# A loop over pairs of experts, written out as straight code

## The chip, the cores and the metric

The kernel runs on one core of one Trainium2 chip. Its time is the device time of one execution in microseconds, as the median of several runs. A core has five engines that run on their own and wait for each other through semaphores: TensorE (PE in the profile, its weight loads PEld), VectorE (DVE), ScalarE (ACT), GpSimd (POOL) and SyncE (SP, which here only issues DMAs). Each engine has a program of its own; a loop is a loop in each of the five programs.

## What is computed

A block of attention and a mixture of experts over 32 sequences of 512 rows of 256 features, in float32. The reference, cut to what matters for the change:

```python
h = layernorm(x) * (1 + ca) + sa
x = x + ga * attention(h)                      # one head, 512 x 512 per sequence
h = layernorm(x) * (1 + cb) + sb
scores = softmax(h @ gate_w.T).transpose(0, 2, 1)
topk_w, topk_idx = top_k(scores, 64)           # per sequence and expert, 16 experts
x_tok = take_along_axis(h, topk_idx)           # 64 rows of each sequence for each expert
hid = gelu(x_tok @ Wg.T) * (x_tok @ Wu.T)      # 256 -> 512
eo = (hid @ Wd.T) * topk_w                     # 512 -> 256
out = scatter_add(eo) + shared_expert(h)
x = x + gb * out
```

## The kernel before, in words

The kernel has two halves. The first (`phase_a`) goes over the 32 sequences: layer norm, attention, the second layer norm, the gate, the shared expert and the choice of rows. The second (`phase_b`) is the expert half: 16 experts (E) by 4 groups of rows (NG), 64 steps `step(e, p, g)`, with s = e * NG + g. A group is 512 gathered rows, that is 64 rows from each of 8 sequences.

Each engine's block defines its own `step`, and `phase_b(e, step)` calls it in the same order for every engine. Expert 0 and expert 15 are written out; experts 1 to 14 are a hardware loop, `e.Fori(0, 7)`, whose body is two experts, so eight steps, because the weights alternate between two buffers (`W[0]`, `W[1]`), which must be known when the program is built. In the loop the expert's number is a register: the counts that the engines wait for, the columns of the slot lists (`bass.ds(e, 1)`, L1339 and L1340) and the weights' addresses (`w_exp[m][e + 1]`, L364) are worked out from it as the program runs.

What one step holds, engine by engine:

- TensorE: gate and up projections of the group in four chunks (`e_gate_up`, matmuls through `mm3`, L374 to L376: each product is three matmuls, since a float32 operand is kept as a high and a low part); between the first two pairs of chunks the down projection of the group before (`e_down`); after the third chunk the eight transposes of the next group's rows (`rows_transposes`, L527), which wait for the gather of those rows. A chunk's matmuls wait for `emul_done`, the count of products that VectorE has made, so that its PSUM bank is free. The chunk 0 of a step needs the count s * KF - 1 (KF = 4), which is the third product of the step before.
- ScalarE: a gelu for each chunk (L844), the high part of the hidden rows (L848) and of the transposed rows, and a third of the next expert's weights in steps g = 1, 2, 3 (L839).
- VectorE: the product of gelu and up projection (L1261), the low parts (L1268, L864), and the weighing of the finished rows (`weigh`, L1240).
- GpSimd: copies the group's slots (L1339, L1340), gathers the next group's rows by four indirect DMAs (L1344), then adds the finished rows of the group before into the output by four more (L1397).
- SyncE: once per expert, in step g = 0, after the staging tile is free, three DMAs of 512 KB with the weights of the expert after (L362 to L364). It runs ahead of the others: these DMAs go out while the other engines are at the end of the expert before.

The order on each engine is the order in which the helpers are called; nothing reorders it.

Of the kernel before, what the change touches and what calls it, by code (L numbers as in the profile page):

```python
# [28 lines left out]
E, F = 16, 512  # L29
# [5 lines left out]
NG = B // GROUP  # L35
# [15 lines left out]
def block_kernel(nc, x, rot, scale, bias, gate_t, w_exp, w_sh, c, wmod, consts, out):  # L51
# [8 lines left out]
    with ExitStack() as ctx:  # L60
# [201 lines left out]
        def phase_b(e, step):  # L262
            for g in range(NG):
                step(0, 0, g, first=g == 0)
            with e.Fori(0, (E - 2) // 2) as ii:
                for j in (1, 2):
                    for g in range(NG):
                        step(ii * 2 + j, j % 2, g)
            for g in range(NG):
                step(E - 1, (E - 1) % 2, g, last=g == NG - 1)  # L270

# [20 lines left out]
        def _(sp):  # L292
# [65 lines left out]
            def step(e, p, g, first=False, last=False):  # L358

                if g == 0 and not (isinstance(e, int) and e == E - 1):  # L360
                    sp.wait_ge(w_hi, e * 3 + 6)
                    sp.wait_ge(w_lo, e * 3 + 6)  # L362
                    for m in range(3):
                        sp.dma_start(STAGE[:, m * WCOLS:(m + 1) * WCOLS], w_exp[m][e + 1]).then_inc(w_in, 16)  # L364

            phase_b(sp, step)
            sp.wait_ge(y_stored, 16 * B)


        @block.tensor  # L370
        def _(pe):
# [249 lines left out]
            def step(e, p, g, first=False, last=False):  # L621
# [32 lines left out]
                if last:  # L654
                    e_down(s, g, j, range(TT))

            phase_b(pe, step)


        @block.scalar  # L660
        def _(act):
# [171 lines left out]
            def step(e, p, g, first=False, last=False):  # L833
# [7 lines left out]
                for fc in range(KF):  # L841
# [6 lines left out]
                    act.copy(H[g % 2][:, HI, fc, :], HM[:, fc % 2, :]).then_inc(ehid_hi, 1)  # L848

            phase_b(act, step)  # L850


# [618 lines left out]
```

## Time and profile before

| what | value |
|---|---|
| median of three runs | 2411.32 us (2409.66 to 2412.2) |
| the profiled execution | 2410.56 us |
| its span, first to last instruction | 2408.7 us |
| granted TensorE clock, mean | 0.983 |
| TensorE busy (matmuls) | 2241.2 us, 93% |
| VectorE busy | 1654.7 us, 69% |
| GpSimd busy | 1474.0 us, 61% |
| ScalarE busy | 1158.2 us, 48% |

The expert half begins near 1215 us with its first steps overlapping the end of the first half; the loop's body starts on TensorE at about 1320 us and its last round ends at about 2314 us. "Busy" counts the work of an engine's data path; branches, register operations and waits are not busy, but they stand in the views by line under the names of the sequencers (PEldq, DVEq, ACTq, POOLq, SPq). In the chain of waits a row gives its start, its share of the chain in us, and what ran; "issue" is time in which an engine waited for nothing that the profile shows. DMA queue q8 and q14 are of kind "instruction": they bring the programs' code.

### The profile page before, as it was taken

The page shows a single profiled execution, that of the slowest core. Times are in us where ns is not written, and L with a number is a line of the kernel's source. Part 1 is how long each engine was busy: PE and PEld are TensorE (multiplying, and loading weights), DVE is VectorE, ACT ScalarE, POOL GpSimd, SP SyncE. Part 2 cuts the span into 40 slices and gives each one's busy share as a digit, 9 for nine tenths or more (in the row PEclk, how much of TensorE's full clock was granted, in tenths as well). Part 3 has the DMA queues.
Part 4 walks back from the last instruction along what each step waited for, and adds up shares of the span by engine and source line. Part 5 has one row for each costly group of instructions (what it writes and reads, how often), then busy time and mean ns, then how long its engine had stood idle before and what let it go on. Part 6 is the DMA issues. An engine that isn't in the chain of part 4 may idle for free.

```text
span 2408.7 us, 40231 instructions
## 1 busy us (share of the span) xinstructions
PE 2241.2 (93%) x13432; PEld 1958.7 (81%) x13432; DVE 1654.7 (69%) x3122; ACT 1158.2 (48%) x2138; POOL 1474.0 (61%) x1157
## 2 busy tenths in 40 slices
PE   4799999999989999999978999999999999999997
PEld 3688788788778888788866888888888888888886
DVE  5688888899988899999756555555555455555543
ACT  4567567567566566576533333333333333333332
POOL 2666766666756666666534666666666566665654
PEclk8899999999999999999998999999999999999999
DMA  2122122122121121121143434444434444443433
GB/s 99 49 77 74 57 77 75 58 76 74 57 77 67 58 74 68 66 75 67 61 116 73 77 71 85 89 83 88 85 60 89 81 88 88 84 77 70 87 62 44
DMA packets 83175, 179.65 MB, mean 75 GB/s; under 512 B 12288, under 2 KB 47264, under 8 KB 83040
## 3 DMA queue, kind: packets, MB, share of 16 engines
q0 software_dynamic: 49152, 67.14, 17.4%
q1 hardware_dynamic: 33888, 110.54, 13.3%
q8 instruction: 105, 1.72, 0.3%
q14 instruction: 30, 0.25, 0.0%
HBM read 110.29 MB, written 67.34 MB: 74 GB/s over the span
## 4 chain that ended last, share of the span: by engine, by line
PE 57%; POOL 20%; issue 11%; DVE 5%; ACT 3%; DMA 2%; SPq 1%; POOLq 0%; DVEq 0%; ACTq 0%
PE ps L374 17%; PE ps L375 17%; PE ps L376 17%; DVE stage L1049 3%; POOL x_rows L1353 3%; POOL v_f L1312 3%; POOL weights L1330 3%; POOL v_f L1318 2%; POOL hidden L1297 2%; PE ps L527 2%; PE ps L462 1%; POOL out_factor L1383 1%; POOL rstd L1306 1%; PE ps L415 1%; PE ps L437 1%
## 5 line engine op out<-in xcount | busy, mean ns | idle before, releaser
L374 PE MATMUL ps<-x_t,weights 128*128 128x512 f32 x1536 | 613.9, 400 | 24.1 <-DVE hidden_f L1261 14.7
L1397 POOL DMA_INDIRECT out<-x_rows,step_token x256 | 416.7, 1628 | 343.3 <-DVE x_rows L1240 273.1
L375 PE MATMUL ps<-x_t,weights 128*128 128x512 f32 x1536 | 602.8, 392 | 0.0
L376 PE MATMUL ps<-x_t,weights 128*128 128x512 f32 x1536 | 601.1, 391 | 0.0
L374 PE MATMUL ps<-weights,hidden 128*128 128x256 f32 x2048 | 584.0, 285 | 5.1 <-DVE hidden L1268 2.0
L375 PE MATMUL ps<-weights,hidden 128*128 128x256 f32 x2048 | 579.5, 283 | 0.0
L376 PE MATMUL ps<-weights,hidden 128*128 128x256 f32 x2048 | 579.4, 283 | 0.0
L1261 DVE TENSOR_TENSOR hidden_f<-gelu,ps 128x512 f32<-128x512 f32 x256 | 175.6, 686 | 382.2 <-ACT gelu L844 382.1
L844 ACT ACTIVATE gelu<-ps 128x512 f32<-128x512 f32 x256 | 152.4, 595 | 540.5 <-PE ps L376 540.4
L374 PEld LDWEIGHTS ps<-weights,hidden 128*128 128x128 f32 x2048 | 392.1, 191 | 15.8 <-issue 2.5
L375 PEld LDWEIGHTS ps<-weights,hidden 128*128 128x128 f32 x2048 | 392.2, 192 | 7.3
L376 PEld LDWEIGHTS ps<-weights,hidden 128*128 128x128 f32 x2048 | 392.1, 191 | 0.0
L374 PEld LDWEIGHTS ps<-x_t,weights 128*128 128x128 f32 x1536 | 290.9, 189 | 81.2 <-DVE hidden_f L1261 15.7
L376 PEld LDWEIGHTS ps<-x_t,weights 128*128 128x128 f32 x1536 | 290.0, 189 | 63.4
L375 PEld LDWEIGHTS ps<-x_t,weights 128*128 128x128 f32 x1536 | 291.2, 190 | 50.3
L1344 POOL DMA_INDIRECT x_rows<-h_rows,step_token x256 | 258.0, 1008 | 112.7 <-issue 59.5
L1268 DVE TENSOR_TENSOR hidden<-hidden_f,hidden 128x512 fp32r<-128x512 f32 x256 | 176.7, 690 | 128.9 <-ACT hidden L848 128.4
L848 ACT CAST hidden<-hidden_f 128x512 fp32r<-128x512 f32 x256 | 160.1, 625 | 190.1 <-DVE hidden_f L1261 190.1
L1330 POOL TENSOR_TENSOR weights<-k_f,weights 128x1024 fp32r<-128x1024 f32 x32 | 77.9, 2435 | 194.3 <-ACT weights L703 194.3
L726 ACT ACTIVATE gelu<-ps 128x512 f32<-128x512 f32 x128 | 76.6, 599 | 243.8 <-PE ps L376 243.5
L1297 POOL TENSOR_TENSOR hidden<-hidden_f,hidden 128x512 fp32r<-128x512 f32 x96 | 123.5, 1287 | 75.3 <-ACT hidden L731 75.2
L1371 POOL TENSOR_TENSOR y_rows<-y_rows,x_rows 128x1024 f32<-128x1024 f32 x32 | 76.8, 2399 | 128.0 <-DVE y_rows L1007 128.0
(161 smaller groups left out, 3843.1 us busy)
## 6 DMA issues: line engine op xcount, KB each, us to landing
x_rows<-in_x SPq DMA_DIRECT2D x32, 512.0 KB, 3.5
pairs<-mod_rows SPq DMA_DIRECT2D x32, 512.0 KB, 3.7
h_rows<-stage SPq DMA_DIRECT2D x32, 512.0 KB, 2.6
out<-y_rows SPq DMA_DIRECT2D x32, 512.0 KB, 2.7
value_mods<-value_rows SPq DMA_DIRECT2D x32, 384.0 KB, 3.4
stage<-in_wg SPq DMA_DIRECT2D x16, 512.0 KB, 3.6
stage<-in_wd SPq DMA_DIRECT2D x16, 512.0 KB, 6.6
stage<-in_wu SPq DMA_DIRECT2D x16, 512.0 KB, 5.2
```

Source lines behind the costliest of these rows:

```text
L374: pe.matmul(o, lhs(HI), rhs(HI), start=start, stop=False)
L375: pe.matmul(o, lhs(HI), rhs(LO), start=False, stop=False)
L376: return pe.matmul(o, lhs(LO), rhs(HI), start=False, stop=stop)
L844: act.activation(GEL[:, fc % 2, :], bank[:, 0:S], ACT.Gelu).then_inc(egelu_done, 1)
L848: act.copy(H[g % 2][:, HI, fc, :], HM[:, fc % 2, :]).then_inc(ehid_hi, 1)
L1261: dve.tensor_tensor(HM[:, fc % 2, :], GEL[:, fc % 2, :], bank[:, S:], ALU.mult).then_inc(emul_done, 1)
L1268: dve.tensor_tensor(H[g % 2][:, LO, fc, :], HM[:, fc % 2, :], H[g % 2][:, HI, fc, :].bitcast(F32), ALU.subtract).then_inc(ehid_lo, 1)
L1297: pool.tensor_tensor(HID[:, LO, fc, :], HM[:, fc % 2, :], HID[:, HI, fc, :].bitcast(F32), ALU.subtract).then_inc(hid_lo, 1)
L1330: pool.tensor_tensor(K_FLAT[:, LO, :], K_F[:, :, :].rearrange("p k s -> p (k s)"), K_FLAT[:, HI, :].bitcast(F32), ALU.subtract).then_inc(k ...
L1344: pool.indirect_dma_start(out=X[:, g % 2, t * D:(t + 1) * D], out_offset=None, in_=h2_dram, in_offset=bass.IndirectOffsetOnAxis(ap=ICUR[j] ...
L1371: pool.tensor_tensor(Y[:, :, :].rearrange("p t d -> p (t d)"), Y[:, :, :].rearrange("p t d -> p (t d)"), X1[:, p, :], ALU.add).then_inc(y_ ...
L1397: pool.indirect_dma_start(out=out_rows, out_offset=bass.IndirectOffsetOnAxis(ap=ICUR[g][:, t:t + 1], axis=0), in_=X1[:, g % 2, t * D:(t + ...
```

## The change

The loop over pairs of experts in `phase_b` becomes a Python loop over experts 1 to 14, which writes the steps one after the other into each engine's program. The expert's number, and all that is worked out from it, is a constant in each step; the buffer is `j % 2` as before. The first and the last expert are as they were, and no helper is changed.

```diff
         def phase_b(e, step):
             for g in range(NG):
                 step(0, 0, g, first=g == 0)
-            with e.Fori(0, (E - 2) // 2) as ii:
-                for j in (1, 2):
-                    for g in range(NG):
-                        step(ii * 2 + j, j % 2, g)
+            for j in range(1, E - 1):
+                for g in range(NG):
+                    step(j, j % 2, g)
             for g in range(NG):
                 step(E - 1, (E - 1) % 2, g, last=g == NG - 1)
```

## Rows read from the trace of the kernel before

**Rows 1.** The page: busy time of each engine, its share of the span.
```profile
PE 2241.2 (93%) x13432; PEld 1958.7 (81%) x13432; DVE 1654.7 (69%) x3122; ACT 1158.2 (48%) x2138; POOL 1474.0 (61%) x1157
```

**Rows 2.** Busy time by stretch: first half, loop, tail, inside one round.
```profile
core 0: us, PE busy (x) PEld busy (x) DVE busy (x) ACT busy (x) POOL busy (x), PEclk, DMA share, GB/s
...
1330.00:2320.00 990.00, 982.61 (x5794) 868.05 (x5793) 511.00 (x821) 355.57 (x600) 624.15 (x556) 1.00 0.43 81
...
1485.00:1600.00 115.00, 115.00 (x687) 102.20 (x686) 60.82 (x97) 42.42 (x71) 74.02 (x68) 1.00 0.44 84
```

**Rows 3.** The chain that ended last, transposes alone: start, us, what.
```profile
1442.86 0.87 PE ps L527 x8
1460.63 1.06 PE ps L527 x8
1480.60 0.87 PE ps L527 x8
...
1603.72 0.87 PE ps L527 x8
...
1622.46 0.87 PE ps L527 x8
...
2191.24 0.87 PE ps L527 x8
...
2314.36 0.87 PE ps L527 x8
...
2349.54 0.87 PE ps L527 x8
```

**Rows 4.** Waits of TensorE from 1330 to 2320 us: total, times, longest.
```profile
PE ps L374 <- DVE hidden_f L1261: 3.3, 2, 1.9
PE ps L374 <- issue: 3.0, 4, 1.0
PE ps L527 <- DMA x_rows<-h_rows,step_token: 1.1, 3, 0.5
```

**Rows 5.** First back-branch: timeline of TensorE, then the chain; last, the second back-branch's chain.
```profile
1464.06 0.39 PE L376 MATMUL ps<-x_t,weights 128*128 128x512 f32 x1
1466.36 0.49 PE L374 MATMUL ps<-x_t,weights 128*128 128x512 f32 x1 [1.92 <-DVE hidden_f L1261]
...
1466.93 0.39 PE L376 MATMUL ps<-x_t,weights 128*128 128x512 f32 x1
1467.16 0.39 PE L374 MATMUL ps<-x_t,weights 128*128 128x512 f32 x1
...
1464.48 0.61 ACT gelu L844
...
1465.11 0.70 DVE hidden_f L1261
1465.81 0.55 issue
...
1607.36 0.84 issue
```

**Rows 6.** Line L265, the loop: ns min/median/max, first and last start, on each sequencer.
```profile
L265 SPq COMPARE_BRANCH  x7: 40/45/55, 1382.0 to 2235.9; - x7
...
L265 POOLq COMPARE_BRANCH  x7: 40/53/53, 1460.7 to 2314.6; - x7
...
L265 PEldq COMPARE_BRANCH  x7: 83/3708/4686, 1461.0 to 2314.5; - x7
...
L265 ACTq COMPARE_BRANCH  x7: 40/45/45, 1465.9 to 2319.5; - x7
...
L265 DVEq COMPARE_BRANCH  x7: 50/56/63, 1466.6 to 2320.1; - x7
```

**Rows 7.** Gathers near 1888 and 1817 us (us to landing); issues of L364.
```profile
x_rows<-h_rows,step_token POOLq DMA_INDIRECT x4, 5.7
...
x_rows<-h_rows,step_token POOLq DMA_INDIRECT x4, 4.9
...
1879.21 1.08 SPq L364 DMA_DIRECT2D stage<-in_wu  x1
...
L364 SPq DMA_DIRECT2D stage<-in_wu x15: 382/833/3500, 1241.5 to 2234.9; - x15
```

**Rows 8.** DMA queues (packets, MB, share): whole span; 1500:1600; 1460:2320; 1143:1330.
```profile
q8 instruction: 105, 1.72, 0.3%
...
q8 instruction: 5, 0.08, 0.3%
...
q0 software_dynamic: 37184, 50.65, 36.8%
q1 hardware_dynamic: 4752, 17.30, 5.8%
q8 instruction: 54, 0.88, 0.4%
...
q14 instruction: 5, 0.04, 0.1%
```

## The prediction, made before the changed kernel ran

> **What bounds the kernel now.** I read the page first: TensorE is busy for 93% of the span, no other engine over 69% [rows 1]. Then the busy time by stretch, to see where in the span that holds. In the expert half (from about 1330 us) TensorE is busy 982.61 of 990 us at a granted clock of 1.00, and in a stretch of 115 us inside one round of the loop it is busy for all 115.00 us [rows 2]. So the stretch that the change touches is bound by TensorE's own matmuls, and what any edit of control code can give there is no more than the time in which TensorE doesn't run. The third view is the chain that ended last, of which I took the starts of the eight row transposes (L527), since there is one such group in each step of (expert, group of rows): they are a clock of the steps. After the last back-branch seven steps take 2314.36 - 2191.24 = 123.12 us, 17.59 us each; the two steps after the loop's end, which are straight code already, take 35.18 us, 17.59 each [rows 3]. So a step in straight code and one in the loop run at the same pace, and only the steps around a back-branch are longer: 2.4 us over two steps at the first one (1480.60 - 1442.86 = 37.74, against 35.18), and 1.2 us at the second (1622.46 - 1603.72 = 18.74) [rows 3].
>
> **The most that can be had.** Between the transposes at 1442.86 and those at 2191.24 lie 42 steps (43 groups, counted in that view). They take 748.38 us; 42 x 17.59 = 738.7 us. The excess is 9.7 us, and all six back-branches of the loop lie in this stretch (the seventh branch is the one that falls through). The waits of TensorE say how it divides: 6.3 us of idle before L374, six times (3.3 in two, 3.0 in four), and 1.1 us before L527, three times, for a gather that had not landed [rows 4]. The 2.3 us that are left are restarts: after an idle spell the first matmul stands behind its own weight load, and its start is 2.30 us after the one before it with 1.92 us called idle, where 0.23 us is the ordinary distance [rows 5]; the idle time counts from a matmul's modelled end (0.39 us after its start), which hides 0.16 us more of each.
>
> **What the change removes.** The five engines each lose seven compare-branches with the register work around them, and every wait count, semaphore count, slot column (`bass.ds(e, 1)`) and weight address in the 56 steps becomes a constant. On ScalarE, VectorE, GpSimd and SyncE the branch takes 40 to 63 ns [rows 6], and none of these engines is the bound: worth nothing on the path, and if it were not hidden it would be 6 x 0.06 = 0.4 us in all. TensorE's branch is another matter: its seven take 83 ns at the least, 3708 ns in the middle and 4686 ns at most [rows 6]. The 83 ns one is the last, at the loop's end, which is not taken, so the length belongs to the jump back. In the same row group the branch stands on the sequencer, which runs ahead of the array: the one at 1461.0 takes up to 4.7 us and the array still had matmuls to run until about 1464.4; so of each jump 3 us or so are hidden and 0.4 to 1.9 us are seen as idle. Straight code has no jump: this takes away 6.3 us of idle and 6 restarts of some 0.3 us, 8.1 to 8.2 us in all.
>
> The late gathers are the other 1.5 us (1.1 idle and three restarts). Each comes in the step in which SyncE fetches the next expert's weights (1.5 MB) while GpSimd's four gathers run. At the late one near 1888 us the gathers took 5.7 us to land (median of four), and the middle weight DMA took 1.08 us to issue; in the comparable step of the loop's other half, near 1817 us, 4.9 us, and TensorE didn't wait [rows 7]. In the row group of L364 the middle DMA's issue is 382 ns at the least and 833 ns in the middle, so about half of the fifteen are long ones [rows 7]. I can't read from the trace why; the addresses become constants, which could make the seven long issues like the short ones (1.5 us gone), or the long ones belong to the data and stay (nothing gone). I take half: 0.7 us, bounds 0 and 1.5.
>
> **What the change adds.** Code. In the loop TensorE's instructions are fetched again in each round anyway: 54 packets of the instruction queue q8 (16 KB each by the page's 1.72 MB in 105) in 860 us, and five in a quiet 100 us inside a round [rows 8], with TensorE never idle there [rows 2]. Straight code is that quiet stretch throughout: 985 us of loop at one block in 20 us are some 49 blocks, fewer than the loop fetches now. Cost: 0, hidden by the sequencer's lead over the array; if the cover is gone, a block costs what a jump costs, 8.2 / 6 = 1.4 us. The other four engines fetch nothing in the loop: no packet of q14 in 860 us, where five came in the 187 us of straight code before it [rows 8]. At that pace the 985 us will take some 26 blocks of 8 KB that are not fetched now. The nearest row for their price is the same compare-branch that misses, 3.7 us on the sequencer [rows 6]; below, nothing, since straight code before and after the loop ran on these engines, and the two straight steps after it took 17.59 us like the rest [rows 3]. I take 0: code that lies ahead in order is fetched ahead, as q8 does in the quiet stretch. In bandwidth both together are 1 MB in a millisecond, 1 GB/s beside the 81 of this stretch [rows 2]. The work itself (matmuls, evictions, gathers, scatters) is unchanged, in the same order on each queue; no wait is added.
>
> **Sum.** 8.2 us from six jumps and 0.7 us from the gathers: 8.9 us. The profiled execution took 2410.56 us (span 2408.7); the median of the three runs is 2411.32, 0.76 above it. 2411.32 - 8.9 = 2402.4 us, with bounds of 2401.6 (9.7) and 2403.1 (8.2).
>
> **Rivals.**
> The first: the branch is cheap and TensorE's idle time at the back-branch is a wait for data, which straight code keeps. For it: the chain at the first back-branch goes through a gelu (0.61 us) and the product behind it (0.70 us) [rows 5], and four engines branch in 0.06 us; TensorE's 3.7 us could be its sequencer standing behind a full queue. Then the jumps are worth 6 x 0.06 us, and the time is 2411.0, no change. Against it: at the second back-branch the chain holds nothing but 0.84 us of "issue" [rows 5]; the matmul at L374 waits there for the product of the third chunk of the step before (`emul_done` at s * KF - 1), and the product in the chain is that of the fourth; and the same line starts a step inside the round without any idle time [rows 2]. A rule of the Trainium skill speaks for this rival: "Advanced Engine Details and Errata", section Control Flow Timing, puts a compare-and-branch at about 108 ns. By that figure alone six of them would be 0.65 us and the time about 2410.7; the rows of the four other engines are half of it, the middle one of TensorE is thirty times as long, and here the row decides. Chance 0.06.
>
> The second, on the other side: the instruction blocks of the other four engines come late in straight code. Place: GpSimd ahead of the gathers, which in the steps with weight DMAs land with nothing to spare [rows 4, 7], or VectorE's split of the hidden rows, for which the down-projection waits. Price: up to 3.7 us for each of some 26 blocks, 96 us if none is covered; at the 1.4 us that a jump now costs the array, 36 us, and 2411.3 - 9.7 + 36 = 2438. It decides from the third uncovered block on (3 x 3.7 is more than the 9.7 us to be had). Against it: the straight steps after the loop keep the pace [rows 3], though their code had been fetched long before they ran, since q14 moved nothing in those 860 us [rows 8]; what speaks more is that q8 keeps ahead of the engine that eats code fastest. Chance 0.08.
>
> The third: the weight DMAs, issued at constant addresses, collide with the gathers in all fourteen experts and not in three. Each costs 0.4 us of idle and a restart, 0.5 us; 14 x 0.5 = 7 us in place of 1.5. The gain falls to 9.7 - 7 = 2.7 us: 2408.6. Chance 0.04. With it goes a smaller one, a microsecond or three lost at odd places through the changed timing of the queues: 2403 to 2406.5, chance 0.04.
>
> The fourth: the constants never reach the machine code as such and the program is the same work with the same stops: 2411.3. The diff makes a Python loop over integers that all the helpers test for, so 0.02.
>
> **How the numbers follow.** Forecast 0.76, the rivals 0.06, 0.08, 0.04 (and 0.04 for the smaller one) and 0.02. A measurement of this kernel can tell about 0.2% from no change, 4.8 us. Faster by more than that (under 2406.5): 0.76 + 0.04 = 0.80. Within: 0.06 + 0.04 + 0.02 = 0.12. Slower: 0.08. The range starts at 2400, the 9.7 us with a run as far under the median as the lowest one shown (1.7 us), and reaches to 2409, so that it takes in the third rival and leaves out the first, the second and the fourth.
>
> **What would show it.** In the changed kernel's trace: no compare-branch in the expert half; no idle time of TensorE at L374 between the steps; the starts of the L527 groups 17.59 us apart for all 56 steps, with up to three exceptions of 0.5 us; some 49 blocks of q8 and some 20 to 30 of q14 in the former loop's time. The last step of the loop then ends 9 us earlier and nothing moves behind it. Wrong: idle spells of TensorE that repeat every 20 us (q8), gaps on GpSimd or VectorE next to a q14 packet with L527 or L374 waiting behind them, or a gather wait before L527 in each expert.

## The result

| | before | after |
|---|---|---|
| median | 2410.51 us (6 runs, 2408.7 to 2412.2) | 2399.28 us (6 runs, 2397.77 to 2400.28) |
| profiled execution | 2410.56 us | 2400.28 us |
| span | 2408.7 us | 2398.5 us |
| idle before L374 / L527 in the loop's time | 6.3 / 1.1 us | none |
| blocks of code, whole span (q8 / q14) | 105 / 30 | 91 / 45 |

The ratio is 0.9955 (95% interval 0.9944 to 0.9966): 11.2 us faster in the medians, 10.3 us between the two profiled executions. The direction and the mechanism of the jumps are those of the forecast; the time lies 3.1 us under the forecast of 2402.4 and 0.7 us under the range.

Line numbers of the changed kernel are one lower behind `phase_b` (L526 answers to L527, L373 to L374, L363 to L364). Busy time hardly moved, as the work is the same; this is the first line of the page's busy times, to be read against [rows 1]:

```profile
PE 2237.0 (93%) x13432; PEld 1957.9 (82%) x13432; DVE 1654.2 (69%) x3122; ACT 1157.9 (48%) x2138; POOL 1474.2 (61%) x1157
```

Busy time by stretch, the row that answers to 1330:2320 in [rows 2] (columns as there):

```profile
1330.00:2310.00 980.00, 980.00 (x5793) 868.33 (x5792) 510.24 (x822) 355.24 (x600) 624.15 (x556) 1.00 0.44 81
```

TensorE is busy for all of the 980 us where it had missed 7.4 in 990. The view of TensorE's waits, which held three rows in [rows 4], is empty for this stretch. The chain that ended last, transposes alone, as in [rows 3]:

```profile
1442.33 0.87 PE ps L526 x8
1459.93 0.87 PE ps L526 x8
1477.51 0.87 PE ps L526 x8
...
1600.65 0.87 PE ps L526 x8
1618.23 0.87 PE ps L526 x8
...
2181.13 0.87 PE ps L526 x8
...
2304.25 0.88 PE ps L526 x8
...
2339.43 0.88 PE ps L526 x8
```

The steps around the first back-branch take 35.18 us where they took 37.74, the one around the second 17.58 where it took 18.74, and the 42 steps from 1442.33 to 2181.13 take 738.80 us against 748.38. That is 9.6 us of the 10.3 between the profiled executions. Another 0.5 us was there before the loop began (the same group of transposes stands at 1442.33 and at 1442.86) and 0.1 behind it.

DMA queues from 1320 to 2310 us, the queues that bring code (packets, MB, share of the engines), against [rows 8]:

```profile
q8 instruction: 47, 0.77, 0.3%
q14 instruction: 19, 0.16, 0.1%
```

The straight code is there: 47 blocks for TensorE in 990 us where the loop had fetched 54 in 860 us, and 19 blocks for the other four engines, which had fetched none in those 860 us.

### The profile page after: what moved, and what is told of

Same layout as the page of the kernel before. It is cut to its first block, busy times and chain, and to the rows that moved or that the text cites. A ratio compares the mean times of both kernels' runs of the same rounds, so it can differ in the third digit from the quotient of the medians.

```text
span 2398.5 us, 38497 instructions
## 1 busy us (share of the span) xinstructions
PE 2237.0 (93%) x13432; PEld 1957.9 (82%) x13432; DVE 1654.2 (69%) x3122; ACT 1157.9 (48%) x2138; POOL 1474.2 (61%) x1157
## 4 chain that ended last, share of the span: by engine, by line
PE 59%; POOL 19%; issue 11%; DVE 6%; ACT 3%; DMA 2%; SPq 1%; POOLq 0%; DVEq 0%; ACTq 0%
PE ps L373 17%; PE ps L374 17%; PE ps L375 17%; DVE stage L1048 3%; POOL x_rows L1352 3%; POOL v_f L1311 3%; POOL weights L1329 3%; POOL v_f L1317 2%; POOL hidden L1296 2%; PE ps L526 2%; PE ps L461 1%; POOL out_factor L1382 1%; POOL rstd L1305 1%; PE ps L414 1%; PE ps L436 1%
## 5 line engine op out<-in xcount | busy, mean ns | idle before, releaser
L373 PE MATMUL ps<-x_t,weights 128*128 128x512 f32 x1536 | 612.4, 399 | 18.8 <-DVE hidden_f L1260 12.0
L374 PE MATMUL ps<-x_t,weights 128*128 128x512 f32 x1536 | 602.2, 392 | 0.0
L373 PE MATMUL ps<-weights,hidden 128*128 128x256 f32 x2048 | 584.0, 285 | 5.6 <-DVE hidden L1267 2.3
L374 PE MATMUL ps<-weights,hidden 128*128 128x256 f32 x2048 | 579.4, 283 | 0.0
L373 PEld LDWEIGHTS ps<-weights,hidden 128*128 128x128 f32 x2048 | 391.9, 191 | 16.5 <-issue 2.9
L374 PEld LDWEIGHTS ps<-weights,hidden 128*128 128x128 f32 x2048 | 392.2, 191 | 7.3
L373 PEld LDWEIGHTS ps<-x_t,weights 128*128 128x128 f32 x1536 | 290.4, 189 | 73.5 <-DVE hidden_f L1260 12.2
L374 PEld LDWEIGHTS ps<-x_t,weights 128*128 128x128 f32 x1536 | 290.8, 189 | 50.5
```

The lines of the kernel that those rows point to most:

```text
L373: pe.matmul(o, lhs(HI), rhs(HI), start=start, stop=False)
L374: pe.matmul(o, lhs(HI), rhs(LO), start=False, stop=False)
```

## The experiments

Two theories were set against each other. J: TensorE's jump back finds its target no longer held, waits for the code, and the array runs dry. K: the idle time is a wait for data, or for the loops and register work of the other engines. Beside them stood the question that the prediction left open, why three gathers were late.

**TensorE's loop alone, and all the others alone.** Two kernels cut the change in half by engine:

```diff
-        def phase_b(e, step):
+        def phase_b(e, step, straight=False):
...
+            if straight:
+                for j in range(1, E - 1): ...
+            else:
                 with e.Fori(0, (E - 2) // 2) as ii: ...
...
-            phase_b(pe, step)
+            phase_b(pe, step, straight=True)      # first kernel; the second: act, dve, pool and sp
```

> Only TensorE's expert half is written out; the four other engines keep the loop. Theory J (TensorE's own jump back, whose target has to be fetched): the six idle spells before L374 go, the late gathers may stay. 2410.5 - 8.2 = 2402.3 us with the gathers as late as before, 2400.8 if they go too. Rival K (the idle time is a wait for the loops and the register work of the other engines): within 1 us of the kernel before, 2410, and idle time before L374 stays.

> The other half of the same cut: the four other engines are written out, TensorE keeps its loop. Theory J: six jumps of 3.3 to 4.7 us on TensorE's sequencer stay, with 6.3 us of idle and their restarts; only the late gathers (1.5 us) can go: 2409 to 2410.5 us. Rival K: the idle time goes, 2400 to 2402 us.

Measured: with TensorE alone written out 2396.91 us, ratio 0.9952 (0.9938 to 0.9965), beside 2408.28 us of the kernel before on that chip, so 11.4 us, more than the 8.2 to 9.7 that J had put down; with the four others written out 2409.22 us, ratio 1.0007 (0.9998 to 1.0016). The whole effect is TensorE's loop. Waits of TensorE in the loop's time, first kernel (total, times, longest):

```profile
PE ps L532 <- DMA x_rows<-h_rows,step_token: 0.2, 1, 0.2
```

The same view of the second kernel:

```profile
PE ps L379 <- issue: 4.6, 5, 1.2
PE ps L379 <- DVE hidden_f L1266: 1.4, 1, 1.4
PE ps L532 <- DMA x_rows<-h_rows,step_token: 0.8, 1, 0.8
```

and its loop's branch on TensorE (the view by line: ns min/median/max, first and last start):

```profile
L270 PEldq COMPARE_BRANCH  x7: 76/3698/4147, 1458.3 to 2310.7; - x7
```

With 6.0 us of idle in six spells before L379 the loop on TensorE costs what it cost in the kernel before, though no other engine loops. K has fallen. (One spell is put down to VectorE's product L1266; that engine has no loop left in this kernel, and the spell stands behind TensorE's jump like the others.) The jump's 3.7 us is on the sequencer; the array sees 1.0 us of it on average.

**The price of a jump.** A round of four experts, so two jumps back in place of six:

```diff
-            with e.Fori(0, (E - 2) // 2) as ii:
-                for j in (1, 2):
+            with e.Fori(0, (E - 2) // 4) as ii:
+                for j in (1, 2, 3, 4):
                     for g in range(NG):
-                        step(ii * 2 + j, j % 2, g)
+                        step(ii * 4 + j, j % 2, g)
+            for j in range(E - 3, E - 1):
+                for g in range(NG):
+                    step(j, j % 2, g)
```

> A round of four experts on every engine: three rounds, so two jumps back in place of six, and experts 13 and 14 written out. Theory J (a price for each jump): 2399.3 + 2 x 1.4 = 2402.1 us, up to 0.7 us more with late gathers. Rival (the loop costs by its being there: entry, exit, register work in each step): the cost stays with the steps that loop, 48 of 56, so 2399.3 + 11.2 x 48 / 56 = 2408.9 us.

Measured: 2403.38 us, ratio 0.9976 (0.9965 to 0.9986); its runs lie between 2399.02 and 2405.95. In its trace TensorE stands idle before L377 in two spells (waits of TensorE, total, times, longest):

```profile
PE ps L377 <- issue: 2.3, 2, 1.3
PE ps L530 <- DMA x_rows<-h_rows,step_token: 0.5, 1, 0.5
```

Its loop's branch on TensorE, by line as above:

```profile
L265 PEldq COMPARE_BRANCH  x3: 83/3827/4171, 1602.8 to 2169.2; - x3
```

Two taken jumps, two spells, and 1.3 and 1.6 us of excess in the two steps behind them: a price for each jump, and none for a step that merely runs inside a loop. The time alone decides less: on that chip, where the kernel without TensorE's loop took 2396.91 us, J makes it 2396.91 + 2.8 = 2399.7 and the rival 2396.91 + 11.4 x 48 / 56 = 2406.7, and the measured 2403.38 lies between; it is the trace that tells them apart. The profiled execution, 2405.95 us, is the longest of the eight, and it came 5.5 us later out of the first half than the profiled one without TensorE's loop (the same group of transposes stands at 1320.82 and at 1315.29 us), though no line of the first half differs: a time of the whole kernel holds such scatter too.

**Why the jump is so long.** The kernel before, with two of the three matmuls of each product left out in the expert half:

```diff
+            def mm1(o, lhs, rhs, start, stop):
+                return pe.matmul(o, lhs(HI), rhs(HI), start=start, stop=stop)
...
-                        mm = mm3(bank[:, half * S:(half + 1) * S], lambda a: w(j, a, k, fc),
+                        mm = mm1(bank[:, half * S:(half + 1) * S], lambda a: w(j, a, k, fc),
...
-                        mm = mm3(PD[:, t * D:(t + 1) * D], lambda a: H[g % 2][:, a, fc, t * P:(t + 1) * P],
+                        mm = mm1(PD[:, t * D:(t + 1) * D], lambda a: H[g % 2][:, a, fc, t * P:(t + 1) * P],
```

> The kernel before with one matmul in place of three for each product of the expert half: the two with a low part are left out, so TensorE's loop body is some 40% of its code and TensorE isn't the bound there. What is asked is the jump alone. Theory J (the target is no longer held and has to be fetched): the taken compare-branch falls to the 0.2 us that the loops of the first half show, and q8 moves nothing in the later rounds. Rival (a taken jump costs TensorE 3 to 4 us in this half whatever the code's size, or its record holds a wait behind queued matmuls): 3.3 us or more stays. Time: bound by VectorE, somewhere near 2000 us.

Measured: the same loop, the same jumps, and this branch on TensorE (by line, ns min/median/max):

```profile
L265 PEldq COMPARE_BRANCH  x7: 76/208/209, 1431.4 to 2147.8; - x7
```

The DMA queues that moved anything in nearly six of its rounds, 1440 to 2140 us (packets, MB, share):

```profile
q0 software_dynamic: 35944, 49.08, 42.3%
q1 hardware_dynamic: 4752, 17.30, 7.1%
```

No block of code is fetched in these rounds, and the jump takes 0.21 us. This run alone doesn't exclude that a long jump is a wait behind queued matmuls, since the array had stood idle for 6 us and more for a gather just before each of these jumps. The kernel before excludes it. In each of its six long jumps a block of q8 starts, 0.9 to 2.4 us behind the jump's start, and the jump ends 2.3 to 2.7 us after that start: the later the block, the longer the jump. For the first one, from 1460.99 to 1465.68 us, the view of the DMA queues from 1463.2 to 1464.4 us has it (packets, MB, share):

```profile
q8 instruction: 1, 0.02, 4.9%
```

And the array runs dry behind each of the six [rows 4], so nothing was left in the queue. A long jump is a fetch. The time of the kernel with one product, 2227.7 us in a single run, is far from the 2000 that I had put down: TensorE waits 270 us for gathers there and 50 us for VectorE's low parts, so gathers hold it up most; what bounds their chain wasn't tried.

The loops of the first half show the same, in the kernel before (line, branch on TensorE, ns min/median/max):

```profile
L249 PEldq COMPARE_BRANCH  x6: 76/212/223, 497.3 to 939.9; - x6
...
L248 PEldq COMPARE_BRANCH  x2: 76/1818/3559, 717.8 to 1015.8; - x2
```

L249 goes round two sequences, L248 round eight of them. Code sizes can be estimated from the fetches: straight code of the first half takes six blocks of 16 KB in 116 us, at 36.1 us for a sequence some 61 KB for two (an estimate); the expert half takes 47 blocks in 990 us, 13.7 KB a step and 109 KB for the eight of a round. Bodies of about 61 KB jump back in 0.2 us, bodies of about 109 KB and more in 3.3 to 4.7 us. The Trainium skill ("Runtime: NRT & Kernel Launch", Instruction fetch mechanics) says that a taken branch to a target outside the sequencer's present window of two pages stops until the page has been fetched. The long jumps agree, with 3.3 to 4.7 us; if a page is one of the 16 KB blocks seen here, a body of four blocks that jumps back in 0.2 us is more than two pages, and there the measurement decides.

**The late gathers.** First SyncE's loop alone, since constant addresses were one of the prediction's two readings (the same edit, `straight=True` for `sp`):

> Only SyncE's expert half is written out, so that the weight DMAs have constant addresses; all else loops. Theory S (the gathers land late because the middle weight DMA takes 0.8 to 1.1 us to issue in every second expert): the issue of stage<-in_wu is 0.43 us in all fourteen, no wait before L527, 1.5 us faster than the kernel before, 2409 us. Rival (the late gathers come from GpSimd's own loop, or from chance): two to four waits before L527 stay, 2410.5 us. The six spells before L374 stay under both.

Measured: 2409.88 us, ratio 1.0006 (0.9997 to 1.0015), three late gathers with 1.9 us, and the middle weight DMA still takes 975 ns to issue in the middle of its fifteen. Waits of TensorE in the loop's time:

```profile
PE ps L379 <- issue: 4.8, 5, 1.2
PE ps L532 <- DMA x_rows<-h_rows,step_token: 1.9, 3, 1.0
PE ps L379 <- DVE hidden_f L1266: 1.4, 1, 1.4
```

The middle DMA's issues, by line (ns min/median/max):

```profile
L369 SPq DMA_DIRECT2D stage<-in_wu x15: 432/975/2635, 1239.8 to 2233.0; - x15
```

The theory of constant addresses has fallen. The packets of the trace gave another: in the kernel before, the seven long issues that fetch the weights of the loop's experts (0.83 to 1.16 us) all have a block of code on its way. (The longest of the fifteen, 3.5 us at 1241 us, comes before them and has no block within 5 us; what makes it long stays open.) Around one of them, 1451.0 to 1451.4 us, the queue of TensorE's code is at work, as the view of the DMA queues for that stretch shows (packets, MB, share):

```profile
q8 instruction: 1, 0.02, 14.5%
```

The issue of the middle DMA takes 1.06 us there; near 1524 us no block moves, and it takes 0.38 (timeline of SyncE in the kernel before: start, us, what):

```profile
1451.34 1.06 SPq L364 DMA_DIRECT2D stage<-in_wu  x1
...
1524.28 0.38 SPq L364 DMA_DIRECT2D stage<-in_wu  x1
```

To test it, the blocks were moved against the steps, with the loops left alone:

```diff
                 if first:
-
+                    for _ in range(100):
+                        pe.wait_ge(consts_in, 16)
                     pe.wait_ge(group_set, NG)
```

> The kernel before, loops and all, with 100 waits that are already satisfied on TensorE in front of the loop, at a place where it stands idle for 11 us. They move the borders of its 16 KB code blocks against the steps by some 8 us. Theory F (the late gathers come from a code block of TensorE that is fetched in each round at the moment at which SyncE issues the weight DMAs, q8 within 0.5 us ahead of every long issue): no q8 packet within 2 us of these issues, all of them 0.38 us, no wait before L527; 1.5 us faster than the kernel before, about 2407 to 2409. Rival (the late gathers belong to the jump, or to every second expert): two to four waits before L527 as before, no difference. The six idle spells before L374 stay under both.

Measured: 2407.97 us, ratio 1.0002 (0.9992 to 1.0011). Waits of TensorE from 1330 to 2320 us:

```profile
PE ps L374 <- issue: 5.0, 6, 1.2
PE ps L527 <- DMA x_rows<-h_rows,step_token: 0.6, 1, 0.6
```

The middle DMA's issues, by line, to be read against the last row of [rows 7]:

```profile
L364 SPq DMA_DIRECT2D stage<-in_wu x15: 382/383/2828, 1242.3 to 2231.4; - x15
```

The middle issue falls from 833 to 383 ns: most blocks now come some 4 to 6 us away from the weight DMAs. Not all: the blocks slip a little from round to round, two issues inside the loop still met one within 0.5 us (0.91 and 1.21 us), a third ahead of TensorE's loop takes 0.55, and the one gather that was late, by 0.6 us, is the one behind the issue of 1.21 us. So the expected "none" was wrong by one, and the direction was right; the steps' excess over 17.59 us falls from 9.7 to 7.7 us in the trace. The median doesn't show the 1.5 us of theory F; its interval, 1.9 us faster to 2.6 slower, doesn't exclude them either.

Counted over the packets of all nine full-work kernels of this study, fourteen issues of the middle DMA in each (the two ahead of them, for the first weights, are left out, the second being long in all nine, 2.5 to 3.5 us, with no block near): of 126 issues, 52 took over 0.5 us, and each of these had a block of q8 or q14 start between 0.95 us before it and 0.2 us after; of the 74 short ones none had (the limits were read off the data). In the kernel with one product, where no block moves, all fourteen are short (0.38 to 0.44 us). And all ten waits for a gather that the nine traces list from 1330 us on stand in a step with an issue of over 1 us, none in the 73 steps with a short one. A long issue alone doesn't make a gather late, though: the changed kernel has six of them and no wait, with gathers that land 0.08 to 1.05 us ahead of their transposes in the five that stand behind 1330 us. So a long issue is shown to come from a block on its way; that it makes the gather late is argued from their going together. Why the gathers of the changed kernel just made it wasn't tried further. What the loop did was to put the block on the same spot in every round, in its last step, one of the two in a round in which the weight DMAs stand beside the gathers and the margin is small.

**A version that beats both.** The same long jump stands once in the first half, at L248. The changed kernel with that outer loop written out as well, and one with no loop at all:

```diff
-            with e.Fori(0, 2) as g:
+            for g in range(2):
                 with e.Fori(0, GROUP // 2 - 1) as q:
```

> The changed kernel, and besides it the outer loop of the first half (L248, two rounds of eight sequences, on TensorE and VectorE) written out; the inner loops stay. Theory J: that loop has one taken jump, 3.3 to 3.6 us on TensorE's sequencer; TensorE is idle 4.2 to 4.5 us behind it, the granted clock stands at half for 6.8 us, and that sequence takes 43.5 us from one x transpose to the next where its neighbours take 36.0. All 7.5 us go: ratio to the kernel before 0.9955 - 0.0031 = 0.992, some 2391 to 2392 us. Rival (the stop is a wait of the first half's data, the rounds of top-k): no faster than the changed kernel, ratio 0.9955.

> No loop at all, on any engine. Theory J: the other loops of the first half jump back within code that is still held (76 to 230 ns on TensorE), so it is worth 1 us at most beyond the kernel with the outer loop written out: ratio 0.991 to 0.992. Rival B (code fetched for the other four engines costs something in the busier first half): slower than that kernel by 2 us or more.

Measured: 2389.96 us, ratio to the kernel before 0.993 (0.9916 to 0.9943), and with no loop at all 2390.74 us, ratio 0.9929 (0.9915 to 0.9942), beside 2407.84 us. The changed kernel wasn't run on that chip; its interval, 0.9944 to 0.9966, lies just beyond both of these. J had put down 2391 to 2392 for the first. The x transposes of the first half around that jump, in the chain of the changed kernel:

```profile
661.07 1.09 PE ps L461 x8
697.11 1.09 PE ps L461 x8
740.51 1.09 PE ps L461 x8
```

and with the outer loop written out:

```profile
660.71 1.09 PE ps L461 x8
696.75 1.09 PE ps L461 x8
733.27 1.09 PE ps L461 x8
```

The sequence takes 36.5 us in place of 43.4: 6.9 us for one jump of 3.3 us, because TensorE stood idle 4.2 us behind it and then ran at half clock for 6.8 us (granted clock 0.74 from 717 to 730 us in the changed kernel, 1.00 with the outer loop written out). Writing out the inner loops, whose jumps take 0.2 us, brings nothing that can be measured, as J has it, and costs nothing either: the other engines' code, 69 blocks of q14 in place of 45, is fetched ahead in the first half too.

## Why the prediction was right or wrong

**The bound and the most that can be had: right in kind, read as a limit where it was an estimate.** The steps are 17.59 us apart throughout, and the 9.7 us of excess that the chain showed went to the last tenth. But this was one execution. The medians moved by 11.2 us with an interval of 8.2 to 13.5, so 9.6 us is within it; the 0.5 us ahead of the loop belongs to no edit. The miss of 3.1 us adds up so: 0.8 for the gathers (below), 0.8 for the median of the kernel before, and 1.5 that the steps of the loop don't hold. The forecast started from the median of three runs, 2411.32, which three more runs brought to 2410.51. The range's lower end took the scatter of three runs (1.7 us); 24 runs of the kernel before on another chip lie between 2406.24 and 2412.82. The floor of 2400, 9.7 us as the most and 1.7 for the scatter, was too tight for that.

The stretch that the edit touches holds well from trace to trace: from the first transposes in the loop's time to the last of all it takes 1046.9 to 1048.1 us in the three traces with TensorE's loop of two experts as it was, and 1037.8 to 1038.3 in the four without a loop there. That first group, though, stands anywhere between 1315.3 and 1320.8 us in the six traces whose code up to there is the same, and one sequence of the first half alone takes 37.6 us in some executions and 36.0 in others. So the time ahead of the loop scatters by more than the 1.5 us in question. That they come from there isn't shown; they lie within the interval, and what they are stays open.

**The jumps: right.** 8.2 us were put down for six jumps; cutting by engines shows the loop on TensorE to be the whole of it, and six jumps in a trace without other loops leave six spells of 6.0 us, two leave two.

**The gathers: this is the step that failed.** "I take half: 0.7 us, bounds 0 and 1.5." All of the 1.5 us went in the profiled execution, and neither reason offered was the one: constant addresses changed nothing (the issues stay long with SyncE written out, with 1.9 us of waits), and the long issues didn't all go (six of fourteen remain), nor do they belong to the data. They come from blocks of code on the way. TensorE's loop fetched one at the same place of each round, and straight code fetches them at changing places. So the term was to be counted nearly in full: 1.5, a gain of 9.7, and 2401.6 for the time, which is still 2.3 us above what was measured. That nothing at all was left is in part luck: one gather landed 0.08 us ahead, with TensorE's loop alone written out one was late by 0.2 us, and with no loop anywhere two steps took 0.2 us more.

**The added code: right.** Nothing was paid for 47 blocks of q8 (49 forecast) and 19 of q14 (26 forecast, 20 to 30 as the sign): no spell on TensorE, where the price of a missed one had been put at 1.4 us for the array.

**The rivals.** The first (a cheap branch) is refuted by the cut by engines and by the block that starts in each long jump. The figure of about 108 ns that the Trainium skill gives for a compare-and-branch ("Advanced Engine Details and Errata", Control Flow Timing) is met by none of TensorE's taken jumps: they take about 0.2 us where the code is still held and 3.3 to 4.7 where it isn't. The second (late blocks of the other engines) didn't come, not even with every loop written out. The third (late gathers in all experts) came in none, though the margins of down to 0.08 us say that it was near. The fourth is excluded by the 47 and 19 blocks.

## What to carry to other kernels

Before pricing a loop, look at its branch on the engine that sets the pace, and at the instruction queues: if blocks of code move in every round, the body isn't held, the jump back stops the sequencer (here for 3.3 to 4.7 us), and what the array sees of it (0.4 to 1.9 us, once 4.2 and a fallen clock) is what straight code gives back; if nothing moves, the jump is 0.2 us and writing the loop out is worth nothing. Straight code costs little as long as it runs on in order. A wait that shows up at the same spot of each round deserves a look at what else has that period, code fetches among it, before it is put down to the data.

## What was not expected of the hardware

A block of code on its way lengthens the issue of a DMA on SyncE that falls on it: 0.38 or 0.43 us become 0.5 to 1.5, in 52 of 52 cases. A weight DMA with a constant address isn't quicker to issue than one with its address in a register (0.43 us against 0.38 for the middle one at the least). And one jump of 3.3 us in the first half cost 6.9 us, since the idle time behind it was followed by a stretch at half clock.
